# Units sorted by form across neighbouring stretches, and a shorter first row of gathers, in a pairwise recommendation tower

## The edit

Within a stretch the units are sorted: flat ones first in a stretch of an even couple, turned ones first in one of an odd couple, otherwise in the order they had, so that the turned units of couples 2k and 2k+1 adjoin, and the flat ones of 2k+1 and 2k+2. Which units there are, and who reduces each, stays as it was. The first row of gathers holds 7 couples (28 gathers) instead of 10 (40). The other gathers start at unit 1 instead of 6, one couple each 4 units as far as couple 15 of the first half, and each 5 units from there on.

```diff
-GATHER_FIRST, GATHER_FROM, GATHER_STEP = 10, 6, 5
+GATHER_FIRST, GATHER_FROM, GATHER_STEP = 7, 1, 5
+
+GATHER_CLOSE, GATHER_CLOSE_STEP = 16, 4
...
                         add(s=s, n=n, by=by, m=m, c=2 * s + c)
+
+            at = stretches[-1]["first"]
+            units[at:] = sorted(units[at:], key=lambda d: (d["by"] in "TC") == (n % 2 == 0))
             stretches[-1]["end"] = len(units)
...
     for s, n in [(0, n) for n in range(GATHER_FIRST, NC)] + [(1, n) for n in range(NC)]:
+        step = GATHER_CLOSE_STEP if s == 0 and n < GATHER_CLOSE else GATHER_STEP
         for x in range(2):
-            gather_at.setdefault(at + x * GATHER_STEP // 2, []).append((s, 2 * n + x))
-        assert at + GATHER_STEP < [u for u in bank_at if turn_of[(s, n)] in bank_at[u]][0]
-        at += GATHER_STEP
+            gather_at.setdefault(at + x * step // 2, []).append((s, 2 * n + x))
+        assert at + step // 2 < [u for u in bank_at if turn_of[(s, n)] in bank_at[u]][0]
+        at += step
```

## The computation

```python
e = jnp.stack([tbl_0[ids[:, 0]], ..., tbl_39[ids[:, 39]]], axis=1)    # (512, 40, 64)
p = e[:, rowidx]                # all 780 pairs i < j
q = e[:, colidx]
z = jnp.einsum('bie,fie,bif->bi', p, param, q)                        # (512, 780)
h = jnp.concatenate([z, dense_ctx], axis=1)
h = jnp.maximum(h @ W_top1 + b_top1, 0.0)                             # 796 -> 512
h = jnp.maximum(h @ W_top2 + b_top2, 0.0)                             # 512 -> 256
y = h @ W_top3                                                        # 256 -> 1
```

## Baseline

| | before |
|---|---|
| time, median of 3 runs | 370.36 us |
| the profiled execution, its own time | 370.0 us |
| its span in the profile | 368.2 us |
| PE busy | 306.5 us (83%) |
| DVE busy | 256.5 us (70%) |
| ACT busy | 231.1 us (63%) |
| POOL busy | 230.3 us (63%) |

### Its profile

How to read it: one execution, slowest core, us unless ns; L and a number is a source line. 1 busy time by engine, 2 the same in 40 slices (tenths; PEclk the granted TensorE clock), 3 DMA queues, 4 the chain that set the end, 5 groups by cost and what they waited for, 6 DMA issues and landing times.

```text
span 368.2 us, 7041 instructions
## 1 busy us (share of the span) xinstructions
PE 306.5 (83%) x2192; PEld 157.6 (43%) x2192; DVE 256.5 (70%) x278; ACT 231.1 (63%) x1784; POOL 230.3 (63%) x239
## 2 busy tenths in 40 slices
PE   0330324899999997998999999999999999999997
PEld 0110101335444343543445454555454444556664
DVE  0010104899899995989989587787889999995550
ACT  1000000998959967689966288989488999893003
POOL 5777750468878885887886387787478675561000
PEclk9999999999999998999999999999999999999999
DMA  3121211443644550553112533333733333100000
GB/s 77 25 56 26 65 25 43 127 153 106 222 154 151 175 174 13 179 187 83 24 36 59 165 105 127 101 109 107 312 130 133 141 122 103 47 1 3 0 2 0
DMA packets 13799, 35.57 MB, mean 97 GB/s; under 512 B 4801, under 2 KB 6081, under 8 KB 12610
## 3 DMA queue, kind: packets, MB, share of 16 engines
q1 hardware_dynamic: 8642, 29.88, 23.6%
q0 software_dynamic: 5120, 5.25, 6.1%
HBM read 35.12 MB, written 0.00 MB: 95 GB/s over the span
## 4 chain that ended last, share of the span: by engine, by line
PE 56%; another core or an unknown queue 13%; DVE 13%; issue 8%; ACT 7%; POOL 2%; DMA 1%; DVEq 0%
PE upsum L620 19%; PE upsum L615 12%; DVE prod L689 11%; PE zbank L570 9%; ACT prod L727 5%; PE abank L514 4%; PE upsum L514 4%; PE abank L492 2%; PE upsum L582 2%; POOL emb L445 2%; DVE z L663 1%; PE upsum L586 1%; PE abank L550 1%; PE upsum L639 1%
## 5 line engine op out<-in xcount | busy, mean ns | idle before, releaser
L727 ACT ACTIVATE prod<-prod 128x64 f32<-128x64 f32 x864 | 206.5, 243 | 5.1 <-DVE prod L689 2.4
L445 POOL DMA_INDIRECT emb<-tbl,rows_id x160 | 151.6, 948 | 72.0 <-issue 37.9
L727 ACT ACTIVATION_READ_ACCUMULATOR prod<-prod 128x1 f32 x864 | 163.3, 189 | 0.9 <-issue 0.9
L689 DVE TENSOR_TENSOR prod<-upsum,emb 128x1024 f32<-128x1024 f32 x108 | 128.2, 1217 | 19.9 <-PE upsum L620 11.7
L620 PE MATMUL upsum<-w,xT 64*128 64x512 f32 x432 | 114.5, 630 | 15.4 <-ACT xT L704 11.9
L689 DVE TENSOR_TENSOR prod<-upsum,xT 128x1024 f32<-128x1024 f32 x72 | 85.9, 1217 | 37.3 <-remote 16.6
L468 POOL TENSOR_TENSOR prod<-prod 128x512 f32<-128x512 f32 (+2 forms) x73 | 77.9, 1070 | 29.4 <-DVE prod L689 25.8
L615 PE MATMUL upsum<-xT,w 64*128 64x256 f32 x576 | 80.8, 405 | 7.2 <-issue 4.5
L615 PEld LDWEIGHTS upsum<-xT,w 64*128 64x128 f32 x576 | 55.4, 193 | 35.2 <-issue 18.4
L620 PEld LDWEIGHTS upsum<-w,xT 64*128 64x128 f32 x432 | 37.7, 188 | 61.7 <-DVE prod L689 25.3
L570 PE MATMUL zbank<-prod,sel 128*32 128x256 f32 x696 | 50.4, 388 | 0.0
(11 more groups left out here) (42 smaller groups left out, 165.2 us busy)
## 6 DMA issues: line engine op xcount, KB each, us to landing
emb<-tbl,rows_id POOLq DMA_INDIRECT x160
w<-param SPq DMA_DIRECT2D x2, 1248.0 KB
w<-param SPq DMA_DIRECT2D x2, 1152.0 KB
w<-param SPq DMA_DIRECT2D x2, 1120.0 KB
w<-param SPq DMA_DIRECT2D x2, 1024.0 KB
w<-param SPq DMA_DIRECT2D x2, 992.0 KB
w<-W_top SPq DMA_DIRECT2D x7, 256.0 KB
w<-param SPq DMA_DIRECT2D x2, 896.0 KB
```

Of the source, the lines that this page charges most:

```text
L445: pool.indirect_dma_start(emb[:, c, f, :], None, tables[f], bass.IndirectOffsetOnAxis(ap=rows_id[:, c, f:f + 1].bitcast(U32), axis=0),).th ...
L689: dve.tensor_tensor(to.rearrange("p (h q) -> p h q", h=2), t[:], f.broadcast_to([P, 2, BANK]), ALU.mult).then_inc(multiplied, 1)
L727: last = act.activation(ring[:, x * E:(x + 1) * E], ring[:, x * E:(x + 1) * E], ACT.Copy, accum_out=z_view(u)[:, x:x + 1])
```

## Expected

It took gathers to bound the kernel up to about 60 us, then PE, with VectorE close. Sum: 370.4 - 12.5 + 3 - 7 + 5 = 358.9 us; predicted 359 us, range 347 to 373.

## Measured

The edit cost 2.6% of the run time.

The changed kernel takes 380.56 us (median of 9 runs, 378.72 to 381.78) where the kernel before takes 370.64 in the same comparison: a ratio of 1.0255, with a 95% interval of 1.0232 to 1.0278, so about 9.5 us slower by the ratio and 9.9 us between the medians. The profiled execution took 377.93 us.

The account below looks back on a forecast made before the run.

Parts of the forecast that it names:

- Full work begins 12.5 us earlier, near 47 us: Kernel start: first gather row shortened by 10 gathers, 12.5 us; unit 2, taken as tied to gathers, no longer waits until 59.49.
- 3 us are given back when the moved gathers crowd GpSimd: First 37 units: 9 couples of moved gathers at 5 us each plus 1.3 us halvings fill POOL, costing 3 us.
- Fewer changes between the two matmul forms save TensorE 7 us, 50 changes at 0.15 us each: Sorted units on PE: some 19 runs of up to nine remove roughly 50 form changes, about 0.15 us each, saving 7 us.
- Runs of one form give back 5 us, as the engines' needs no longer mix: Flat runs limited by VectorE and ScalarE, turned runs by PE, with three PSUM tiles and eight product slots between: 5 us lost.
- The strongest way to the other side, 374 us: Start stays at 59.5, moved gathers crowd POOL, flat runs stall on ScalarE's and POOL's reductions: 374 us; slower overall 0.24.

## Afterwards

### Why the prediction was wrong

The forecast was 359 us with 0.70 for faster; measured were 380.56 against 370.64 us. The main cause of the slower time is the sort: made alone, with the old gathers, it took 384.39 us against 369.17, 15.2 us more. The shorter first row of gathers, made alone, took 362.97 us, 6.2 us less. Point by point:

- **Full work begins 12.5 us earlier, near 47 us.** Right but for the size, 14.5 us. The prediction tied the hold on unit 2 to the row of gathers without seeing the mechanism, and the mechanism is still open; VectorE reached unit 2 at 44.98 us instead of 59.49. In the kernel before, unit 2's matmuls were recorded as over at 45.1 us and its product began at 59.49; with the gathers replaced by plain loads of fixed rows from SyncE's queue none of units 1 to 3 was held so, and unit 3 ended at 19.8 us instead of 61.6.
- **3 us are given back when the moved gathers crowd GpSimd.** Too small. With only the gathers moved, the lead of 14.2 us at unit 3 was 7.6 at unit 99 and 6.8 at the end, so 7.4 us were given back.
- **Fewer changes between the two matmul forms save TensorE 7 us, 50 changes at 0.15 us each.** This step failed, in its count and in its price. The old order has 60 changes between turned and flat units and the sorted one 34, so 26 go away and not 50. The 0.15 us was read from the chain of waits, 1.13 us for a lone group of matmuls against 0.97 in a group of two. The changed kernel has a turned unit directly in front of a flat one, its matmuls at 90.48 us and the flat one's at 91.45, 0.97 us apart: that change cost nothing. Wherever two units' matmuls adjoin in the trace of the kernel before, the median from start to start is 0.97 us for two turned units and 0.96 for two flat ones, 0.97 from turned to flat and 0.86 from flat to turned. Both forms are recorded with the same tile, 64\*128. The 1.06 us intervals stand in front of sums and turnings (128\*32 and 128\*128), which the sort does not remove. TensorE's busy time rose, from 306.5 to 311.5 us; without gathers it was 301.3 us unsorted and 303.2 sorted.
- **Runs of one form give back 5 us, as the engines' needs no longer mix.** The mechanism was right and this is where the time went, but the term was two to three times too small. With no gathers at all the sort cost 9.5 us (357.61 against 348.15). Over the same 51 units VectorE had 66 us of work and took 68.3 us in the old order and 73.5 in the sorted one. Two engines are overdrawn in turn: ScalarE in a flat run, where every second unit asks 3.9 us of it and VectorE needs 2.9 for two units, and TensorE in a turned run, which has the sums over partitions besides the matmuls. Halving ScalarE's sums left 7.5 us of the gap, cutting TensorE's sums to a quarter of their columns left 10.5, and both cuts together all but closed it (334.15 us sorted, 333.86 unsorted with TensorE's cut alone; the unsorted order with both cuts was not run and would be near 333, an estimate from the 0.9 us that ScalarE's cut was worth there). Each had hidden behind the other.
- **The other 5.7 us of the sort (15.2 less 9.5) appear only with the gathers there.** In the traces the sort cost 3.3 us between units 3 and 48 and 7.9 between 48 and 99 with the gathers, 1.1 and 5.2 without them, so the surplus lies in the first half. The rows fit one reading: a turned run has no halvings for GpSimd, so gathers stand in closer rows, and behind such a row VectorE is released late. In the changed kernel eight gathers in a row, from 87.5 to 97.2 us, lie beside a product that started at 99.06 us with its matmuls recorded as over at 91.62. But with the sort alone VectorE's late idle time (behind both the recorded end of a unit's matmuls and its own work before) rose only from 16.6 to 19.8 us, so this explains part of the 5.7 us, and the rest was not isolated.

The strongest way to the other side, 374 us, named the stalls of the flat runs on ScalarE, but hung them on a start that would not move. The start moved and the time was lost all the same, so that its being nearer to the measured 380.56 us is in part luck.

The granted clock does not account for it: the changed kernel's executions show a mean of 0.977 to 0.995 of full speed, and one at 0.995 took 379.51 us where one at 0.977 took 377.93; and with the sort alone the kernel ran at 0.965 to 0.973 where the kernel before ran at 0.967 to 0.977 on the same chip, and was 15.2 us slower. Both orders with plain loads ran units 49 to 99 at 1.00, and the sort cost 5.2 us there.

### What to carry to other kernels

Units that load the engines differently are best kept mixed: with three PSUM tiles and eight product slots between the engines, the order with 60 changes of form was 9.5 to 15.2 us faster than the one with 34, whose runs reach eleven units. How deep the buffers would have to be for such runs was not tried. A gap that stays when one suspected engine is relieved doesn't acquit it: look in the trace for which wait took the place, and relieve both. And the recorded length of a group of matmuls can reach past the start of the next (1.14 us long, the next one 0.97 us behind its start); the cost of a change between forms is read from the distance between starts, and the number of changes can be counted in the list of units.

### What the runs showed of the hardware

While GpSimd issued indirect gathers back to back, what TensorE had finished by its records reached the other engines late: 11.5 us for unit 1 of the kernel before (matmuls recorded to 25.5 us, VectorE's product at 37.06), 14.4 us for unit 2 (45.1 and 59.49), and 8.8 us for unit 2 of the changed kernel, whose row is shorter (36.1 and 44.98). With the gathers alone moved it was 11.5 us for unit 1, but only 1.9 us for unit 2, whose matmuls ended at 43.4 us, behind the row's end at 40.5. Within later work of the kernel before and the changed one, VectorE idled over 1.5 us behind the recorded end of a unit's matmuls and its own work in front of 11 products; each lies beside a row of four to eight gathers or within 4.1 us behind one, and starts 2.4 to 7.4 us behind its matmuls' recorded end: in the kernel before, six gathers from 133.3 to 140.5 us and a product at 142.1 whose matmuls were recorded to 137.9. With plain loads no product did so, and the sum of such idle time from unit 3 on fell from 16.6 to 4.3 us in the old order. The Trainium skill, Perfetto Trace Analysis, section Tensor Engine Instruction, says that the end of a TensorE instruction in a profile is estimated and not observed. By that, these traces can't tell matmuls that ended late from a signal that came late; they show only that VectorE, ScalarE and SyncE's next DMA of weights, all of which had waited for TensorE, went on at the same moment, 99.06 to 99.15 us in the changed kernel. The cause stays open.

Eighty plain loads of 64 KB each in pieces of 256 bytes took SyncE 0.51 us each to issue, from 2.7 to 43.9 us, with the DMA engines at a mean share of 0.56; each landed some 2.2 us after its issue. The load of weights that full work waited for stood behind them in the queue and was issued at 44.47 us. Forty indirect gathers of the first couples had taken GpSimd until 52.9 us, one each 1.25 us, so the plain form began full work only 10 us before the kernel before (49.59 us against 59.49).
